# Twelve paced runs of eight indirect DMAs in the expert stage of a two-layer decoder kernel

**Trace summary.** How to read it: one execution, slowest core, us unless ns; L and a number is a source line. 1 busy time by engine, 2 the same in 40 slices (tenths; PEclk the granted TensorE clock), 3 DMA queues, 4 the chain that set the end, 5 groups by cost and what they waited for, 6 DMA issues and landing times. The chain is left out here.

```text
span 1940.8 us, 45795 instructions
## 1 busy us (share of the span) xinstructions
PE 1522.7 (78%) x16504; PEld 1176.6 (61%) x16505; DVE 1080.0 (56%) x2898; ACT 1034.4 (53%) x2057; POOL 544.2 (28%) x568
## 2 busy tenths in 40 slices
PE   4899599995999761575163784499998879999798
PEld 2788477773777640465063773366666458888576
DVE  6233388887777540332021454399875556776863
ACT  4333489983888520144042563366774456666385
POOL 0000133330555357513716005541110024343000
PEclk9999899995999865678576896799999889999799
DMA  7599877761111311123122331100000222111101
GB/s 253 137 238 242 230 214 212 199 181 48 28 29 27 130 37 61 36 63 91 58 78 79 85 96 44 33 23 1 1 1 1 80 67 61 60 58 43 58 23 66
DMA packets 181079, 168.32 MB, mean 87 GB/s; under 512 B 22112, under 2 KB 167008, under 8 KB 177888
## 3 DMA queue, kind: packets, MB, share of 16 engines
q1 hardware_dynamic: 172768, 149.93, 27.7%
q0 software_dynamic: 8192, 16.79, 2.9%
HBM read 88.02 MB, written 64.49 MB: 79 GB/s over the span
## 5 line engine op out<-in xcount | busy, mean ns | idle before, releaser
L662 POOL TENSOR_TENSOR core_spread<-core_top,g_delta 128x512 bf16<-128x512 bf16 x192 | 200.2, 1043 | 367.4 <-DVE core_top L720 311.5
L707 DVE TRANSPOSE_TENSOR_REDUCE core_top<-core_p_s 128x32 bf16<-128x1024 f32 x192 | 240.0, 1250 | 112.1 <-PE core_p_s L845 109.4
L754 ACT ACTIVATE core_prob<-core_p_s 128x1024 f32<-128x1024 f32 x192 | 196.6, 1024 | 105.8 <-PE core_p_s L813 101.4
L845 PEld LDWEIGHTS core_p_s<-core_qm,core_kst 64*128 64x128 f32 x3072 | 189.4, 190 | 79.9 <-issue 69.2
L845 PE MATMUL core_p_s<-core_qm,core_kst 64*128 64x128 f32 x3072 | 225.9, 287 | 11.0 <-ACT core_qm L781 8.6
L863 PE MATMUL core_p_o<-core_vb,core_prob 128*64 128x36 f32 x6144 | 216.7, 227 | 9.7 <-DVE core_on L740 9.2
L863 PEld LDWEIGHTS core_p_o<-core_vb,core_prob 128*64 128x64 f32 x6144 | 195.4, 138 | 35.8 <-issue 12.4
L771 ACT ACTIVATE core_kst<-attn_kt,g_const 128x256 f32 (+1 forms) x384 | 162.9, 497 | 14.6 <-PEq L435 12.1
L906 POOL DMA_INDIRECT experts_yg<-rows_of_experts,experts_index x128 | 123.1, 962 | 154.3 <-DMA rows_of_experts<-experts_yb 116.2
L1161 PE MATMUL moe_p_h<-moe_xtb,moe_held 128*128 128x128 f32 x640 | 107.5, 294 | 71.3 <-issue 57.3
L1380 DVE TENSOR_TENSOR experts_yb<-moe_p_y,moe_b3w 128x128 f32<-128x128 f32 x160 | 46.6, 292 | 195.9 <-DMA g_x<-in_x 91.5
(11 more groups left out here) (260 smaller groups left out, 2783.6 us busy)
## 6 DMA issues: line engine op xcount, KB each, us to landing
bias_scratch<-bias_keep SPq DMA_DIRECT2D x64, 512.0 KB, 6.8
core_bt<-bias_scratch SPq DMA_DIRECT2D x64, 512.0 KB, 5.1
core_vb<-attn_v SPq DMA_DIRECT2D x384, 36.0 KB, 1.9
moe_xb<-rows_to_experts SPq DMA_DIRECT2D x80, 128.0 KB
rows_of_experts<-experts_yb SPq DMA_DIRECT2D x80, 128.0 KB
core_mt<-in_mask SPq DMA_DIRECT2D x64, 128.0 KB
rows_to_experts<-g_zero SPq DMA_DIRECT2D x3, 2560.0 KB, 19.4
g_x<-in_x SPq DMA_DIRECT2D x8, 512.0 KB, 6.8
```

What stands on the lines that cost most here:

```text
L662: nc.gpsimd.tensor_tensor(spread[:, par, :, :], bc(top2[:, par, :].rearrange("p (n o) -> p n o", o=1), PARTS, 16, 32), bc(g.delta[:].rearr ...
L707: v.tensor_reduce(top[:, par, :], p_s[:, slot, :, :].rearrange("p g (n c) -> p (g n) c", c=32), AX.X, ALU.max, apply_transpose=True).then_ ...
L754: nc.scalar.activation(prob[:, par, :, :, :, :, :].rearrange("p g b h r i -> p (g b h r i)"), p_s[:, ph % SLOTS, :, :].rearrange("p g c -> ...
L845: last = mm(p_s[:, slot, half, at:at + 2 * SEQ], kst[rows, gs, 2 * sub + b, jh, :], qm[rows, gs, 2 * sub + b, :], start=not mask and at == ...
```

**Starting point.**

- median of 3 runs: 1930.93 us (1930.46 to 1935.35)
- profiled execution, its own time: 1942.61 us
- its span, first to last instruction: 1940.8 us
- mean granted clock of PE: 0.878
- PE busy: 1522.7 us, 78% of the span
- DVE busy: 1080.0 us, 56%
- ACT busy: 1034.4 us, 53%
- POOL busy: 544.2 us, 28%
- indirect DMAs out to the experts (L1091): 128 of 962 ns mean on POOL
- indirect DMAs back (L906): 128 of 962 ns mean on POOL

**Computes.**

```python
def _L0_ffn_ref(da_input_thoughts, Wr, br, W1, b1, W2, b2, W3, b3):
    x = da_input_thoughts
    logits = jnp.einsum('bsd,de->bse', x, Wr) + br
    probs = jax.nn.softmax(logits, axis=-1)
    top_w, top_i = jax.lax.top_k(probs, K)                  # K = 2 of 8 experts
    top_w = top_w / jnp.sum(top_w, axis=-1, keepdims=True)
    cw = jnp.sum(jax.nn.one_hot(top_i, n_experts, dtype=x.dtype) * top_w[..., None], axis=2)
    out = jnp.zeros_like(x)
    for e in range(n_experts):
        h = jnp.einsum('bsd,dh->bsh', x, W1[e]) + b1[e]
        h = jnp.einsum('bsh,hk->bsk', h, W2[e]) + b2[e]
        a = jax.nn.silu(h)
        y = jnp.einsum('bsh,hd->bsd', a, W3[e]) + b3[e]
        out = out + cw[..., e:e + 1] * y
    return out
...
x = x + _L0_ffn_ref(_layernorm(x, axis=-1), ...)
```

**Change tried.** POOL's part of the expert stage is rewritten; nothing else is. The 32 DMAs of dispatch 3 now come ahead of all returns, and these 32, wave 0's 32 returns and wave 1's 32 are each cut into four runs of eight DMAs (four tiles). Each of the twelve runs first waits (`paced`) on `s_e`: for 40, 50, 60 and 70 finished blocks ahead of the four runs of dispatch 3, for 80, 90, 100 and 110 ahead of wave 0's returns, for 120, 130, 140 and 150 ahead of wave 1's. The waits that were there (`s_ld` for dispatch 3, `fetch_wait` for the returns) stay, and the number of DMAs and their contents are the same. Dispatch 3 began after wave 0's 40 blocks and 20 returns and now begins after the 40 blocks; the first of wave 0's returns moves from 40 finished blocks to 80, and the first of wave 1's from 80 to 120.

```diff
+                APART = 10
+                quarters = [range(n, n + PER_CHUNK) for n in range(0, WTILES, PER_CHUNK)]
+
+                def paced(n):
+                    pool.wait_ge(s_e, BLOCKS + APART * n)
+
-                def dispatch(w):
+                def dispatch(w, tiles=range(WTILES)):
                     pool.wait_ge(s_xn, WTILES // 2 * (w + 1))
                     pool.wait_ge(s_xn_too, WTILES // 2 * (w + 1))
                     pool.wait_ge(s_index, w + 1)
                     if w >= 3:
                         for n in range(RING):
                             pool.wait_ge(s_ld[n], 16 * ((w - 2) * BLOCKS // PERIOD))
-                    for t in range(WTILES):
+                    for t in tiles:
                         for j in range(2):
                             nc.gpsimd.indirect_dma_start(
...
                 dispatch(0)
                 dispatch(1)
                 dispatch(2)
-                fetch_wait(pool, g, 0)
-                fetch(nc, g, 0, range(10))
-                dispatch(3)
-                fetch(nc, g, 0, range(10, WTILES))
-                fetch_wait(pool, g, 1)
-                fetch(nc, g, 1, range(WTILES))
+                for n, tiles in enumerate(quarters):
+                    paced(n)
+                    dispatch(3, tiles)
+                for w in range(2):
+                    fetch_wait(pool, g, w)
+                    for n, tiles in enumerate(quarters):
+                        paced(WCHUNKS * (w + 1) + n)
+                        fetch(nc, g, w, tiles)
```

**Forecast.** POOL's indirect DMAs in a row were taken to hold PE, costing 125.5 us; twelve runs of eight at 9.6 us cost 115, so 1930.93 - 10 gives 1921 us. The forecast's own range was 1905 to 1935, cost bounds 1867 and 1965.

**Effect.**

| | before | after |
|---|---|---|
| median | 1930.7 us (1928.96 to 1935.35, 4 runs) | 1913.75 us (1910.25 to 1922.59, 4 runs) |
| profiled execution, its own time | 1942.61 us | 1922.59 us |
| first to last finished block | 323.4 us (848.41 to 1171.84) | 307.4 us (845.87 to 1153.25) |

What follows compares the result with a forecast made beforehand.

Steps and rivals of the forecast that it cites:

- What bounds: Expert stage: while POOL issues indirect DMAs in a row, PE nearly stands still; 125.5 us lost for 96 DMAs.
- something else holds PE: Rival, expert stage: the slow stretches belong to those blocks, so moving DMAs changes nothing; 1931 us, chance 0.08.
- The twelve waits cost nothing: POOL's waits in the expert stage: no other work there, nobody waits for the DMAs behind them; cost nothing.
- The cost of a run of eight: Expert stage: eight blocks take 18.9 us instead of 9.37, a loss of 9.6 us for each of twelve runs.
- three steps of 1.9 us at half clock: Blocks after each run's pause: three come 1.9 us apart at the fallen clock, the eighth ending at +18.4 us.
- The sum: Whole kernel: twelve runs cost 115 us against 125.5, a gain of 10 us, so 1921 us.
- PE is held longer after each run: Rival, between a run's last DMA and the next finished block: release of 2.7 us or more; 1965 us at 5.6; chance 0.21.
- the 1.87 of the earlier trace rows: Memory stage: after eight returns end, an ACT copy held up by PE starts 1.87 us later; taken as PE's release.
- the run of 32: Expert stage before the change, 32 DMAs from 1027.91 us: lost 41.0 us, first block 5.6 us after the last DMA's end.
- A short run costs little: Rival, expert stage: PE hardly held in ten microseconds or clock stays up; twelve runs cost 61 us or less, 1867 us; chance 0.19.
- break-even: Expert stage: a run of eight costing 125.5 / 12 = 10.46 us would leave the time unchanged.

Runs made afterwards that it cites:

- plain returns: The changed kernel with the 64 returns of waves 0 and 1 as plain DMAs, dispatch 3 still indirect: 1851.28 us, ratio 0.9518 to the kernel before.
- runs of four: The changed kernel's 96 DMAs issued in 24 groups of four, five finished blocks apart: 1874.77 us, ratio 0.9697 to the kernel before.
- single DMAs: The changed kernel's 96 DMAs issued one by one, each waiting for one or two more finished blocks: 1855.30 us, ratio 0.9588 to the kernel before.

**Why the prediction was right, point by point.**

- **What bounds.** That POOL's indirect DMAs hold PE was read from two runs in which the last block on time came 1.3 us after the first DMA. The plain returns confirm it and narrow it: it is the indirect form, not any DMA. The rival that something else holds PE (chance 0.08) falls.
- **The twelve waits cost nothing.** Right: nobody waited for a return, and the runs stayed apart, 19.5 to 23 us from start to start where one combine or none lies between.
- **The cost of a run of eight** was the one unknown: 9.6 us forecast (9.5 by its own steps, 18.9 less 9.37), 9.1 measured over the twelve. In the run shown its steps held to 0.25 us up to the seventh block, but for the third, 0.7 us later than forecast, which delayed nothing. The last was mis-sized: three steps of 1.9 us at half clock were assumed, and the third took 1.02 us; the granted clock was back at 1.00 at about 969 us, ahead of it. In the other six runs without a combine that step took 0.4 to 1.2 us too.
- **The sum.** In the profiled executions 20.0 us were won where 10 were forecast. 12 x 0.5 = 6 us of the missing 10 come from that term, all inside the stretch; the 4 others lie outside it, where the change does nothing, and for these the trace shows no cause. By the medians 7 us are missing; where they lie in those executions isn't known.
- **The rivals.** *PE is held longer after each run*: no, the release came 1.7 to 2.0 us after POOL's last DMA, near the 1.87 of the earlier trace rows. Taking the run of eight and not the run of 32 was right, since the release grows with the length of a run. That an ACT copy in another stage gave the figure for a finished block here was luck in part. *A short run costs little*: wrong for eight, and less wrong the shorter the run, 2.6 us for four. No threshold shows: the clock falls ten times with runs of four too, and they cost no more where it does.
- **What was not seen.** I took 10.46 us per eight DMAs for a break-even and asked only whether eight come out below it. The two prices at hand, 84.5 for 64 and 41.0 for 32, already said that the price is close to proportional with a small free start; how far down that goes was the question worth asking, and there, with single DMAs, lay another 58 us.

**What to carry to other kernels.**

When one engine's work in a row stops another, measure how long the other still gets on, and cut the work into pieces of about that length or less: here cutting 96 indirect DMAs from two runs into twelve won 17 us, and into single ones 78. Look for the same pattern wherever the same instructions stand in a row, not only where the stall was first seen; spreading the indirect DMAs of the stages ahead and behind won another 46 us. And splitting an indirect DMA makes it worse: its price, and POOL's time on it, hardly depend on its rows.

**What the runs showed of the hardware.**

- While POOL issues indirect DMAs in a row, PE's own instructions are slowed, not only its signals. In the changed kernel's PE timeline, during the dispatches ahead of the blocks, the transposes of one group, which have no wait between them, start 2.1 and 2.8 us apart and take 0.37 us each:

```profile
725.99 0.37 PE L1122 MATMUL moe_p_x<-g_const,moe_xn 128*128 128x128 f32 x1 [2.41 <-issue]
728.09 0.37 PE L1122 MATMUL moe_p_x<-g_const,moe_xn 128*128 128x128 f32 x1 [1.73 <-issue]
730.89 0.37 PE L1122 MATMUL moe_p_x<-g_const,moe_xn 128*128 128x128 f32 x1 [2.43 <-issue]
```

- It is not the loading of PE's instructions by DMA: from 1030 to 1067 us of the kernel before, inside the run of 32, the DMA view has no packet on the two queues that the page calls instruction, and PE was held.
- What in the chip joins the two stays open: no experiment here separates the steps of POOL's work on an indirect DMA, or what PE needs for its next instruction. All runs were recorded by the profiler, so they don't tell either whether an unrecorded execution is held as much.
- An indirect DMA of 64 rows takes POOL 0.90 us, one of 128 rows 0.96, a plain one of 128 rows 0.54.
